# First pair of heads: score steps by query halves, head placements one head after the other, maximum rows in four pieces

**Profile.** One profiled execution on the slowest core, in us unless ns is written; L12 is line 12 of the kernel. 1 busy time (PEld: TensorE's weight loads), 2 busy tenths in 40 slices (PEclk: granted clock), 3 DMA queues, 4 the chain that ended last, 5 costly groups with the idle time before them and its releaser, 6 DMA issues.

```text
span 233.5 us, 8464 instructions; the slowest of 8 cores (231.5 to 233.5 us)
## 1 busy us (share of the span) xinstructions
PE 225.3 (97%) x3046; PEld 167.7 (72%) x3046; DVE 175.1 (75%) x316; ACT 146.8 (63%) x223; POOL 174.1 (75%) x140
## 2 busy tenths in 40 slices
PE   6988889999999999999999999999999999999995
PEld 6922456566666756666675667689999989899995
DVE  2879659778888788888888889974768758856433
ACT  3276575676576666766857667466636467676771
POOL 5479789997667878496784968896993776976662
PEclk9999999999999999999999999999999999999999
DMA  4965744525507333560610350000000000000000
GB/s 123 257 200 139 169 106 114 182 70 136 182 3 173 90 128 70 135 180 6 163 42 1 75 135 3 0 3 3 3 3 3 4 3 3 0 3 28 3 3 22
DMA packets 11063, 17.32 MB, mean 74 GB/s; under 512 B 2040, under 2 KB 6160, under 8 KB 11024
## 3 DMA queue, kind: packets, MB, share of 16 engines
q1 hardware_dynamic: 10896, 16.77, 27.4%
q10 hardware_dynamic: 128, 0.02, 0.1%
HBM read 7.06 MB, written 0.26 MB: 31 GB/s over the span
## 4 chain that ended last, share of the span: by engine, by line
PE 87%; DVE 4%; SPq 2%; issue 2%; DMA 2%; ACT 1%; DVEq 0%; POOL 0%; POOLq 0%; ACTq 0%
PE psum L557 12%; PE psum L553 12%; PE psum L519 10%; PE psum L596 7%; PE psum L594 7%; PE psum L598 7%; PE psum L495 4%; PE psum L767 2%; PE psum L769 2%; PE psum L744 2%; PE psum L768 2%; PE psum L740 2%; PE psum L741 2%; PE psum L481 2%; PE psum L532 2%
## 5 line engine op out<-in xcount | busy, mean ns | idle before, releaser
L1053 POOL TENSOR_TENSOR probs_lo<-probs 128x1024 f16<-128x1024 f32 x48 | 97.0, 2032 | 31.1 <-ACT probs L899 30.1
L1139 DVE TENSOR_REDUCE mcol<-psum 128x1 f32<-128x1024 f32 x64 | 77.4, 1220 | 11.6 <-PE psum L519 11.3
L899 ACT ACTIVATE probs<-psum 128x1024 f32<-128x1024 f32 x64 | 65.5, 1025 | 31.0 <-PE psum L553 27.3
L594 PE MATMUL psum<-v_ext,probs 128*128 128x65 f16 x512 | 53.7, 193 | 0.0
L596 PE MATMUL psum<-v_ext,probs 128*128 128x64 f16 x512 | 53.7, 195 | 0.0
L598 PE MATMUL psum<-v_ext,probs_lo 128*128 128x65 f16 x512 | 53.5, 191 | 0.0
L594 PEld LDWEIGHTS psum<-v_ext,probs 128*128 128x128 bf16 x512 | 47.8, 97 | 5.7
L596 PEld LDWEIGHTS psum<-v_ext,probs 128*128 128x128 bf16 x512 | 47.6, 97 | 5.5
L598 PEld LDWEIGHTS psum<-v_ext,probs_lo 128*128 128x128 f16 x512 | 47.6, 99 | 0.0
L557 PE MATMUL psum<-q_both,k_stack 128*128 128x512 f16 (+1 forms) x160 | 38.1, 336 | 0.8 <-DMA k_one<-k_nat 0.8
L1071 POOL TENSOR_TENSOR h_lo<-h 128x256 f16<-128x256 f32 x49 | 31.1, 647 | 10.1 <-ACT h L937 9.4
(11 more groups left out here) (124 smaller groups left out, 424.9 us busy)
## 6 DMA issues: line engine op xcount, KB each, us to landing
stage<-late SPq DMA_DIRECT2D x9, 512.0 KB, 5.3
k_stack<-k_nat SPq DMA_DIRECT2D x32, 128.0 KB, 2.4
q_both<-q_nat SPq DMA_DIRECT2D x16, 128.0 KB, 2.4
k_one<-k_nat SPq DMA_DIRECT2D x16, 128.0 KB, 2.4
stage<-w_rest SPq DMA_DIRECT2D x3, 384.0 KB, 7.9
q_both<-q_nat SPq DMA_DIRECT2D x16, 64.0 KB, 2.0
xb<-x SPq DMA_DIRECT2D x2, 256.0 KB, 3.5
stage<-w_first SPq DMA_DIRECT2D x3, 128.0 KB, 4.6
```

The lines of the kernel that those rows point to most:

```text
L594: pe.matmul(o, ph, v[:, 0:HEAD + 1], start=(kt == 0 and t == 0), stop=False, skip_group_check=True)
L899: nc.scalar.activation(probs[:, g % RING, :], unit_banks(("scores", g)).rearrange("p a b -> p (a b)"), ACT.Exp, scale=SCALE).then_inc(s_ex ...
L1053: nc.gpsimd.tensor_tensor(probs_lo[:, g % RING, :], p, high_half(p), ALU.subtract).then_inc(s_lop, 1)
L1139: nc.vector.reduce_max(mcol[:, pair % 2, h, t:t + 1], unit_banks(("max", m)), AX.XY).then_inc(s_red, 1)
```

**Old kernel.**

| what | value |
|---|---|
| time, median of 3 runs | 234.4 us |
| span of the profiled execution, slowest core (core 0) | 233.5 us |
| spans of all 8 cores | 231.5 to 233.5 us |
| TensorE matmul busy | 225.3 us (97%) |
| VectorE busy | 175.1 us (75%) |
| GpSimd busy | 174.1 us (75%) |
| ScalarE busy | 146.8 us (63%) |
| chain that ended last: TensorE's share | 87% |
| granted TensorE clock, mean of core 0 | 0.999 |

**Task.**

```python
def attn(x):                                   # x: [4, 1024, 128]
    q, k, v = (einsum('bsd,dhk->bshk', x, W) + b for W, b in ((Wq, bq), (Wk, bk), (Wv, bv)))
    scores = einsum('bqhk,bshk->bhqs', q, k) / sqrt(64)
    p = softmax(scores, axis=-1)
    ctx = einsum('bhqs,bshk->bqhk', p, v)
    y = x + einsum('bqhk,hkd->bqd', ctx, Wo) + bo
    return (y - mean(y)) * rsqrt(var(y) + 1e-3) * gamma + beta

def ffn(x):
    r = softmax(x @ Wr + br); r = r * top2_mask(r); r = r / r.sum(-1)
    h = relu(einsum('bsd,edh->ebsh', x, W1) + b1)
    return einsum('bse,ebsd->bsd', r, einsum('ebsh,ehd->ebsd', h, W2) + b2)

x = x + attn(layernorm(x))
x = x + ffn(layernorm(x))
```

**Modification.** In pair 0 the order of the steps changes. A score step there takes 4 key tiles and 256 queries in place of 2 key tiles and 512 queries, first half of the queries for head 0 and head 1, then the second half. The first pair's maxima come in the order of those steps (`max_parts`), six of them ahead of the steps in place of eight. The row of maxima goes over in four pieces of 256 queries. The placements of pair 0 are issued for head 0 and then for head 1, each head with semaphores of its own. Most steps of pair 0 issue their scores ahead of the item that goes through bank 7, and the order of these items changes. A fourth projection stands ahead of the first maximum, and GpSimd forms the low part of pair 0's second half of K ahead of a part of the weights. The first pair closes its context four times in place of two. Semaphore counts are changed to match.

```diff
 def step_parts(g):
 
     p, s = divmod(g, STEPS)
+    if p == 0:
+        return p, s // 2 % 2, range(4 * (s % 2), 4 * (s % 2) + 4), s // 4 * HALF, HALF
     if p < SPLIT:
...
+CLOSED[0, 0] = CLOSED[0, 1]
+
+
+CLOSE_BANK = [6] * (2 * SPLIT + 2) + [6, 5] * 3 + [6, 4]
...
+ROWS_BEFORE = {0: ("rows", 0, 1, 0), 2: ("rows", 0, 0, 1), 3: ("rows", 0, 1, 1)}
+
+
 def through_bank7(g):
 
     p, s = divmod(g, STEPS)
     if p == 0:
-        return [("proj", 2, "k0"), ("proj", 0, "v1"), ("rows", 0, 1), ("proj", 2, "k1"), ("proj", 2, "q"),
-                ("proj", 1, "v0"), ("rows", 1, 0), ("proj", 1, "v1")][s]
+        return [("proj", 2, "k0"), ("proj", 0, "v1"), ("proj", 2, "k1"), ("proj", 1, "v0"), ("proj", 2, "q"),
+                ("proj", 1, "v1"), ("rows", 1, 0), None][s]
...
-FIRST_MAX, NATURAL_MAX = 8, 6
+FIRST_MAX, NATURAL_MAX = 6, 7
 NATURAL = set(range(NATURAL_MAX)) | {8}
-MAX_DONE = [8, 8, 9, 10, 12, 14, 15, 16]
+MAX_DONE = [7, 8, 9, 11, 12, 13, 15, 16]
...
+def max_parts(m):
+
+    if m < 8:
+        return 0, m // 2 % 2, 2 * (m // 4) + m % 2
+    return m // 8, m // 4 % 2, m % 4
...
-    return g == 1
+    return g < STEPS - 2
+
+
+def close_before_low(g):
+
+    return LAG < g < STEPS
...
+        def wait_stacks(engine, pair, h=None):
+
+            if pair == 0:
+                for head in range(2) if h is None else [h]:
+                    engine.wait_ge(s_first_kq[head], 16 * 4)
+            else:
+                engine.wait_ge(s_kq[pair % STACKS], 16 * 8 * placed_before(pair))
...
+        def row_placed(pair, h, half=1):
+
+            return s_row[h], 16 * (half + 1 if pair == 0 else pair + 2)
...
-            place_q_high(0)
-            place_k_high(0)
-            place_q_low(0)
-            place_k_low(0)
+                                 q_nat[h * HEAD:(h + 1) * HEAD, pair % 2, 1, :]).then_inc(
+                                     s_kq[b] if pair else s_first_kq[h], 16)
+
+            for h in range(2):
+                place_q_high(0, [h])
+                place_k_high(0, [h])
+                place_q_low(0, [h])
+                place_k_low(0, [h])
...
+            def first_rows_of_max(h, half):
+                pe.wait_ge(s_red, 4 * half + 2 * h + 2)
+                pe.wait_ge(*bank7_free(("rows", 0, h, half)))
+                pe.transpose(psum[0:HT, 7, 0:P], mcol[:, 0, h, HT * half:HT * (half + 1)], ident[:]).then_inc(s_mt, 1)
...
-                if g == FIRST_USE[pair]:
-                    pe.wait_ge(*second_stacks_placed(pair))
+                if g == FIRST_USE[pair, h]:
+                    wait_stacks(pe, pair, h)
+                    wait_second_stacks(pe, pair, h)
                 if UNIT_BEFORE["scores", g]:
                     pe.wait_ge(*unit_free(("scores", g)))
                 q = slice(q0, q0 + nq)
                 for second in range(2):
-                    if second and g == FIRST_USE[pair, h]:
-                        pe.wait_ge(s_row[h], 16 * (pair + 1))
+                    if second and (g == FIRST_USE[pair, h] or pair == 0 and keys[0] == 0):
+                        pe.wait_ge(*row_placed(pair, h, q0 // HALF if pair == 0 else 1))
...
-            for i in range(3):
+            for i in range(4):
                 first_projection(i)
             max_tile(0)
             max_tile(1)
-            first_projection(3)
             first_projection(4)
+            first_projection(5)
             max_tile(2)
-            first_projection(5)
+            first_projection(6)
+            first_rows_of_max(0, 0)
             max_tile(3)
-            first_projection(6)
             max_tile(4)
-            rows_of_max(0, 0)
             max_tile(5)
 
             pe.wait_ge(*projection_read((1, "q")))
 
             for g in range(TOTAL + 1):
+                if g in ROWS_BEFORE:
+                    first_rows_of_max(*ROWS_BEFORE[g][2:])
                 if scores_first(g):
                     scores(g)
...
-                if g == 0:
-                    for m in range(NATURAL_MAX, FIRST_MAX):
-                        max_tile(m)
...
 
+            def first_rows_of_max(h, half):
+                i = ROWS_AT[0, h, half]
+                act.wait_ge(s_mt, i + 1)
+                nc.scalar.activation(mrow_first[:, h, half, :], psum[0:HT, 7, 0:P], ACT.Copy,
+                                     bias=HEADROOM / SCALE, scale=-1.0).then_inc(s_mr, 1)
+                act.wait_ge(s_mr, i + 1)
+                act.dma_start(q_max[HEAD:HEAD + 1, 0, h, half * HALF:(half + 1) * HALF],
+                              mrow_first[:, h, half, :]).then_inc(s_row[h], 16)
...
-            for i in range(6):
+            for i in range(5):
                 projection_high(FIRST[i])
-            rows_of_max(0, 0)
-            projection_high(FIRST[6])
+            first_rows_of_max(0, 0)
+            for i in range(5, 7):
+                projection_high(FIRST[i])
 
...
+                if g in ROWS_BEFORE:
+                    first_rows_of_max(*ROWS_BEFORE[g][2:])
...
             weights_high(0)
+            projection_low(BY_POOL[0])
             weights_low(0)
-            for what in BY_POOL[:4]:
+            for what in BY_POOL[1:4]:
...
+                if close_before_low(g) and closes(g - LAG):
+                    close_context(g - LAG)
...
```

More of the change, by code:

```diff
@@ L67 @@
 CLOSED = {(step_parts(g)[0], step_parts(g)[3] // HALF): n + 1 for n, g in enumerate(CLOSING)}
-CLOSE_BANK = [6] * (2 * SPLIT) + [6, 5] * 3 + [6, 4]
+CLOSED[0, 0] = CLOSED[0, 1]
+CLOSE_BANK = [6] * (2 * SPLIT + 2) + [6, 5] * 3 + [6, 4]
 FIRST_USE = {}
@@ L101 @@
 PROJ = list(FIRST)
-USES = [("proj",) + FIRST[3], ("rows", 0, 0)]
+USES = [("proj",) + FIRST[3], ("rows", 0, 0, 0)]
 for _g in range(TOTAL + LAG):
+    if _g in ROWS_BEFORE:
+        USES.append(ROWS_BEFORE[_g])
     _u = through_bank7(_g)
@@ L244, in build_program @@
         mcol, mrow = sb("mcol", [P, 2, 2, QT], F32), sb("mrow", [QT, 2, 2, P], F16)
+        mrow_first = sb("mrow_first", [HT, 2, 2, P], F16)
         probs, probs_lo = sb("probs", [P, RING, 2 * 512], F32), sb("probs_lo", [P, RING, 2 * 512], F16)
@@ L290, in build_program @@
         s_c32, s_plp = sem("projection_float32"), sem("projection_lo_by_gpsimd")
+        s_first_kq = [sem(f"first_pair_stacks_placed{h}") for h in range(2)]
+        s_first_lo1 = [sem(f"first_pair_second_stacks_placed{h}") for h in range(2)]
         s_kq = [sem(f"stacks_placed{b}") for b in range(STACKS)]
@@ L348, in placed_before, with wait_second_stacks @@
         def placed_before(pair):
[L350 to L356, removed]
+            return pair // STACKS + (1 if pair % STACKS else 0)
+        def wait_stacks(engine, pair, h=None):
[4 more added lines that the diff above has]
+                engine.wait_ge(s_kq[pair % STACKS], 16 * 8 * placed_before(pair))
+        def wait_second_stacks(engine, pair, h=None):
+            if pair == 0:
+                for head in range(2) if h is None else [h]:
+                    engine.wait_ge(s_first_lo1[head], 16)
+            else:
+                engine.wait_ge(s_lo1[pair % STACKS], 16 * 2 * placed_before(pair))
+        def row_placed(pair, h, half=1):
+            return s_row[h], 16 * (half + 1 if pair == 0 else pair + 2)
         def proj_bank(i):
@@ L393, in sync_program, with place_k_high, place_k_low @@
                 sp.dma_start(b2_sb[r:r + EXPERTS, :], dram["b2"]).then_inc(s_small, 16)
-            def place_k_high(pair):
+            def place_k_high(pair, heads=range(2)):
                 b = pair % STACKS
                 sp.wait_ge(s_phi, PROJ_AT[pair, "k1"] + 1)
-                for h in range(2):
+                for h in heads:
+                    placed = s_kq[b] if pair else s_first_kq[h]
                     r = slice(h * HEAD, (h + 1) * HEAD)
-                    sp.dma_start(k_stack[0:HEAD, b, h, :], k_nat[r, pair % 2, 0, :]).then_inc(s_kq[b], 16)
-                    sp.dma_start(k_stack[HEAD:P, b, h, :], k_nat[r, pair % 2, 0, :]).then_inc(s_kq[b], 16)
-            def place_k_low(pair):
+                    sp.dma_start(k_stack[0:HEAD, b, h, :], k_nat[r, pair % 2, 0, :]).then_inc(placed, 16)
+                    sp.dma_start(k_stack[HEAD:P, b, h, :], k_nat[r, pair % 2, 0, :]).then_inc(placed, 16)
+            def place_k_low(pair, heads=range(2)):
                 b = pair % STACKS
@@ L408, in place_k_low, with place_q_high, place_q_low @@
                 sp.wait_ge(*low_done((pair, "k1")))
-                for h in range(2):
+                for h in heads:
                     sp.dma_start(k_one[0:HEAD, b, h, :],
-                                 k_nat[h * HEAD:(h + 1) * HEAD, pair % 2, 1, :]).then_inc(s_lo1[b], 16)
-            def place_q_high(pair):
+                                 k_nat[h * HEAD:(h + 1) * HEAD, pair % 2, 1, :]).then_inc(
+                                     s_lo1[b] if pair else s_first_lo1[h], 16)
+            def place_q_high(pair, heads=range(2)):
                 b = pair % STACKS
```

(35 more changed lines are left out.)

**After the run.** Change in run time: +2.7%.

The changed kernel is slower: 240.3 and 241.4 us against 234.4 us, a ratio of 1.0273 (95% interval 1.0245 to 1.0301). In two further executions (258.8 and 261.5 us) two cores of one die had a mean granted clock of 0.87 to 0.88; they make the median of all four 250.09 us, and executions like them are left out of every time and ratio from here on.

What follows compares the result with a forecast made beforehand. TensorE, fully busy from 36 to 60 us, was taken as the bound, so only earlier idle time could go: roughly 2.5 us earlier start, most given back, net 1 us gained; 233.4 us predicted, range 232.1 to 234.9.

Steps and rivals of the forecast that it cites:

- what is given back: First pair's steps: most of the roughly 2.5 us earlier start is lost again to stalls, net 1 us gained.
- earlier start: First pair: stacks issued head by head let the first exponential start roughly 2.5 us earlier.
- new stalls: First pair, ahead of the third and fourth steps: TensorE waits about 1 us and up to 1 us for late maxima.
- the last stack's DMA: First pair, before the first scores: the chain follows this DMA for 4.04 us to 23.88; first scores start at 24.02.
- The wait ahead of the third step: Third step's scores need the unit of the seventh maximum, free near 26.5: a stall of about 1 us.
- head 1's placements: Stacks landing near 24 hold the third pair's first projection, so VectorE stands still from 22.3 to about 24.5.
- The wait ahead of the fourth step: The row for the fourth step needs the eighth maximum, near 28.4: a stall of up to 1 us.
- VectorE's old idle time absorbs part of its delay: First pair: VectorE's old idle time of 2.22 us takes up part of its delay.
- The later stall of 0.66 us goes with the new order: After the first steps: an existing stall of 0.66 us disappears with the changed order.
- The other side named by the prediction: Late maxima, four ScalarE row pieces and GpSimd's unchanged queue stall TensorE with fewer fillers: 235.1 us; slower had chance 0.23.

**Why the prediction was wrong.**

233.4 us was forecast, within 232.1 to 234.9, and the changed kernel took 240.3 us. Its work is the same (TensorE busy 224.7 us before and 224.9 us after, on a core at full clock).

**The main cause.** TensorE waits for other engines in the first pair's steps, and its clock falls behind these waits. Between the first maximum and 40 us it waited 1.07 us before and 4.61 us after the change, and one core, which has the full clock in both (core 2), grew from 231.9 to 235.2 us; all of that delay is there by 48 us, and none is added later (the copy of one row near 44 us came 3.4 us later, one near 150 us also 3.4 us later). On six of the other seven cores the granted clock fell to 0.50 for some microseconds behind such waits, which cost them up to 3.3 us more. Two runs show that these are two costs. With unread multiplies put into the waits, the waits stayed as long (34.34 us from the first maximum to the copy of the second pair's second row of maxima in both), but the clock was 1.000 on all cores and the ratio to the kernel before fell from 1.0273 to 1.0151: the clock cost about 1.2%, 2.9 us, and the waits the other 1.5%. With the last row piece moved behind the fourth step's scores, the largest wait fell from 1.71 to 0.72 us and the stretch to that row from 34.34 to 33.65 us.

**The step that failed: what is given back.** The forecast was 2.5 us of earlier start less about 1.5 us of new stalls, 1 us gained. On core 2 the start came 1.2 us earlier and the second row of the second pair 3.9 us later, both counted from the first maximum: about 5.0 us were given back, where 1.5 were forecast. The waits make up most of it: they grew by 3.5 us. On top of that comes the clock, 2.9 us, which the sum did not have. The parts follow.

**The gain held on one core only.** The prediction read from the chain that the last stack's DMA, 4.04 us, held the first scores, and took 2.5 us for the earlier start. That row came from the slowest core, and there alone did TensorE wait for a stack (0.80 us). On core 2 the first scores began right behind the eighth maximum without a wait, and TensorE of cores 1 to 7 was idle for 2.1 us from 12 to 40 us against 3.1 us on core 0. The first exponential now comes 8.68 us behind the first maximum on core 0 and on core 2; before, it came 10.81 us behind it on core 0 and 9.84 us on core 2. So the start moved by 2.1 us on core 0, near the forecast, and by 1.2 us on core 2, where the placements had held nothing; the seven cores without that wait limit what the kernel can gain.

**Stalls given back: one right in size, one right in place, two missed.** The wait ahead of the third step for the seventh maximum was put at about 1 us and measured 0.86, in the way forecast as far as VectorE goes: idle until the third pair's first projection, then a reduction. But it was not head 1's placements that held VectorE, as the prediction had it. VectorE stood behind ScalarE's read of that projection, and the program lets ScalarE read it only behind the first exponential and TensorE's scores for the seventh maximum: on core 2 these ended near 22.98 us and the read, which waits for both heads' placements too, began at 23.08. On four cores with a lower clock the profile names those scores as what ScalarE waited for, 0.76 to 1.22 us. With the seventh maximum issued early, beside the row piece's move, the wait went. So the size came right in part by luck. The wait ahead of the fourth step was put at up to 1 us, for the eighth maximum; it was 1.71 us and had another cause, the read of the third pair's second half of K from PSUM bank 7. That read comes one exponential, one ScalarE read and one VectorE read after the third step's late scores, and the last row piece, and so the fourth step's scores, are queued behind it. The waits of 0.83 and 0.75 us at the start were left out: with the projections moved ahead of them, the fourth to sixth maxima stand side by side, each needing a reduction of 1.22 us, and ScalarE reads the second pair's Q only behind the row piece's copy and issue of 1.18 us.

**"VectorE's old idle time absorbs part of its delay" failed.** Idle time of an engine covers a delay only if nobody waits for its result there; here each late read held bank 7 or a pair of banks.

**"The later stall of 0.66 us goes with the new order" failed outright.** That stall, 0.66 us on core 0 and 0.51 us on core 2, was a wait of TensorE for VectorE's read of the third pair's second half of K from bank 7. It is the same read that makes the 1.71 us after the change: the stall didn't go, it grew by over 1 us and moved from a projection to the last row piece. A further one of 0.46 us, at the transpose of the second pair's first row, came on top.

**The other side named by the prediction was right in kind and far off in size.** It had late maxima, four row pieces issued by ScalarE and GpSimd's queue stall a TensorE with fewer fillers, for 0.7 us in all (235.1 us); the kernel lost 5.9 us. Late maxima and a row piece did stall it. GpSimd did not by any row: no wait of TensorE from 8 to 50 us names it on any core of the changed kernel; its queue wasn't unchanged either, as the change has it form one part of K earlier.

**The clock was left out.** In the kernel before it was 0.999 to 1.000 on all cores, and the prediction took it as fixed. The Trainium skill, "TensorE: Matmul & The Clock Gate", section "A second HAM failure mode: psum-queue depth-cycling", tells of a kernel cycling through PSUM banks in which TensorE idled briefly but often enough between groups of matmuls for its clock to swing between the half and the full rate. This trace agrees in kind: no single wait on core 2 was longer than 1.71 us, and core 0 fell to 0.50 behind the same waits (0.82, 0.76, 0.86 and 1.71 us). Whether a core falls behind the first waits, the later ones, both or neither differed from core to core and from run to run, and the slowest core sets the time.

**What the runs don't settle.** The order alone, put on the kernel before, took 240.5 us (ratio 1.0214), and the halves with the old order 241.7 to 242.5 us (1.0308). Each part of the change is enough for the loss, and the parts don't add. With the two largest waits cut (1.71 to 0.90 us, 0.86 to 0.27 us), a core at full clock was still at 234.4 us and the kernel at 239.4 to 240.5 us. That core lies 2.5 us above 231.9 us, and the waits left on it are 2.3 us more than before the change (3.33 against 1.07 us), so they account for most of it by size. Which part of the change makes them wasn't taken apart further: that the early ones (0.83 and 0.54 us) come from maxima standing side by side is argued from the trace only.

**What to carry to other kernels.**

Where an engine is the bound, ask of each reordering what it runs while each result is on its way: work placed late is cover, and starting something earlier by taking its cover away only moves the wait. Before building a gain on a wait, look whether the other cores have it too. And price new waits of TensorE twice, once for their length and once for the clock behind them: here 3.5 us more of waits came with 2.9 us for the lower clock.

**What was not expected of the hardware.**

- The granted clock fell to 0.50 on cores whose waits were the same as those of cores that kept 1.000: in one execution of the changed kernel cores 0 and 4 waited 0.82, 0.75 or 0.76, 0.86 and 1.71 us, and core 4 kept 1.000 with a span of 235.8 us while core 0 had 0.50 from 30 to 32 us, a mean of 0.993 and 236.8 us.
- A float32 multiply of 128 columns against a 128x128 identity runs as two instructions of about 0.12 us: 14 rows took 1.67 us in the kernel before, and 7 multiplies show as 14 rows in the version whose waits were filled with unread multiplies.
- The DMA issue of a row piece of 512 bytes held ScalarE's queue for 1.18 us at 17.5 us and for 0.57 us at 21.2 us (core 2; 1.04 to 1.38 us and 0.57 to 0.59 us over all cores).
